# The decay product of a recurrent stage: one float32 row against three eight-bit parts on 97 rows

### What does this kernel compute?

```python
n, t, c = x.shape                                        # 16, 64, 128
R = (_time_interp(x, EPS_R) @ Wr.T + br).reshape(n, t, H, HS)    # H * HS = 1024 channels
K = (_time_interp(x, EPS_K) @ Wk.T + bk).reshape(n, t, H, HS)
V = (_time_interp(x, EPS_V) @ Wv.T + bv).reshape(n, t, H, HS)
w = jax.nn.relu(time_decay).reshape(1, 1, H, HS)
t_rem = (t - jnp.arange(1, t + 1, dtype=x.dtype)).reshape(1, t, 1, 1)   # 63, 62, ... 0
W = -w * t_rem
e = jnp.exp(jnp.clip(W + K, -20.0, 10.0))
past_attention = jnp.cumsum(e * V, axis=1)
past_energy = jnp.cumsum(e, axis=1)
eu = jnp.exp(jnp.clip(U.reshape(1, 1, H, HS) + K, -20.0, 10.0))
A = shift(past_attention) + eu * V
B = shift(past_energy) + eu
out = (jax.nn.sigmoid(R) * (A / B)).reshape(n, t, -1) @ Wo.T + bo
```

### Which lines change?

The decay row becomes three rows of bfloat16 values whose sum is the float32 value: the value rounded to eight significant bits, the rest rounded to eight, and what is then left. They lie on partitions 0, 64 and 96 of a tile of 97 partitions; all other rows are zero. The remaining times (whole numbers up to 63) are copied to bfloat16. The product then sums over 97 rows of bfloat16. POOL clears the tile, SP waits for that and loads the same row three times, POOL applies -relu to the whole tile and makes the parts by copies and subtractions. The tile has a new place of its own beside the old one.

```diff
-        decay_row = cb(NCH * P)[0:1]
+        decay_f = cb(NCH * P)[0:97]
+        decay_16 = cb(NCH * P // 2).bitcast(BF16)[0:97]
+        t_rem16 = sb("t_rem16", [P, S], BF16)
...
-            sp.dma_start(decay_row, decay).then_inc(s.decay_in, 16)
+            sp.wait_ge(s.decay_0, 1)
+            for r in (0, 64, 96):
+                sp.dma_start(decay_f[r:r + 1], decay).then_inc(s.decay_in, 16)
...
                 if n == 0:
-                    pe.wait_ge(s.gw_set, 2)
+                    pe.wait_ge(s.decay_set, 6)
                 pe.wait_ge(s.eu_done, n + 1)
-                mm(half(pA, h), decay_row[:, ch * P:(ch + 1) * P], rows(c("t_rem")[0:1], 8), start=False,
+                mm(half(pA, h), decay_16[:, ch * P:(ch + 1) * P], rows(t_rem16[0:97], 8), start=False,
                    skip_group_check=True).then_inc(s.w_psum, 1)
...
             last.then_inc(s.consts_set, 1)
+            g.memset(decay_f, 0.0).then_inc(s.decay_0, 1)
             pool.wait_ge(s.const_in, 16)
+            g.tensor_copy(t_rem16[:], c("t_rem"))
             pool.wait_ge(s.par_in, 16)
...
-            pool.wait_ge(s.decay_in, 16)
-            g.tensor_scalar(decay_row, decay_row, 0.0, -1.0, ALU.max, ALU.mult).then_inc(s.gw_set, 1)
+            pool.wait_ge(s.decay_in, 48)
+            g.tensor_scalar(decay_f, decay_f, 0.0, -1.0, ALU.max, ALU.mult).then_inc(s.decay_set, 1)
+            pool.wait_ge(s.decay_set, 1)
+            g.tensor_copy(decay_16, decay_f).then_inc(s.decay_set, 1)
+            for i, first in enumerate((64, 96)):
+
+                rest, part = decay_f[first:97], decay_16[first:97]
+                pool.wait_ge(s.decay_set, 2 + 2 * i)
+                g.tensor_tensor(rest, rest, part, ALU.subtract).then_inc(s.decay_set, 1)
+                pool.wait_ge(s.decay_set, 3 + 2 * i)
+                g.tensor_copy(part, rest).then_inc(s.decay_set, 1)
```

More of the change, by code:

```diff
@@ L210, in build_program @@
         s.w_in = [sem(f"w_in{j}") for j in range(4)]
+        s.decay_0 = sem("decay_0")
         s.decay_in = sem("decay_in")
+        s.decay_set = sem("decay_set")
         s.w_psum = sem("w_psum")
```

### What did one profiled run look like?

How to read it: one execution, slowest core, us unless ns; L and a number is a source line. 1 busy time by engine, 2 the same in 40 slices (tenths; PEclk the granted TensorE clock), 3 DMA queues, 4 the chain that set the end, 5 groups by cost and what they waited for, 6 DMA issues and landing times.

```text
span 383.0 us, 8710 instructions
## 1 busy us (share of the span) xinstructions
PE 328.0 (86%) x3639; PEld 193.1 (50%) x3639; DVE 280.3 (73%) x440; ACT 207.0 (54%) x341; POOL 84.9 (22%) x79
## 2 busy tenths in 40 slices
PE   5279699999998799999999988894796899999882
PEld 1122233333332267898888864441233477777671
DVE  2869777889899866886666664579772578898766
ACT  2985975698997633223323234548944245555431
POOL 3101343547666228000000000000001422332000
PEclk9756699999999999999999999897578899999997
DMA  5930000007697660000000000000000011220001
GB/s 165 402 151 0 1 1 2 0 0 110 93 208 98 153 219 2 3 2 3 3 3 2 2 2 2 1 0 2 0 0 0 0 24 31 39 31 3 2 3 56
DMA packets 31609, 17.40 MB, mean 45 GB/s; under 512 B 26321, under 2 KB 28625, under 8 KB 31442
## 3 DMA queue, kind: packets, MB, share of 16 engines
q1 hardware_dynamic: 31570, 16.84, 17.9%
HBM read 11.59 MB, written 5.24 MB: 44 GB/s over the span
## 4 chain that ended last, share of the span: by engine, by line
PE 63%; ACT 15%; DVE 13%; issue 7%; POOL 1%; DMA 1%; DVEq 0%; SPq 0%; ACTq 0%; POOLq 0%
PE psum L460 55%; PE psum L806 3%; PE psum L642 2%; PE psum L609 2%; DVE arena_b L1470 2%; ACT arena_b L1196 2%; ACT arena_b L1047 1%; ACT psum L1043 1%; ACT logg L990 1%; ACT arena_b L1033 1%; ACT arena_b L1027 1%; ACT psum L1038 1%; ACT arena_b L1149 1%; DVE arena_b L1700 1%; DMA const<-in_const 1%
## 5 line engine op out<-in xcount | busy, mean ns | idle before, releaser
L1290 POOL TENSOR_TENSOR arena_a<-arena_a,arena_b 128x1024 f32<-128x1024 f32 x15 | 31.8, 2121 | 62.7 <-DVE arena_b L1444 62.7
L460 PE MATMUL psum<-arena_b 64*64 64x9 f32 (+2 forms) x804 | 38.6, 290 | 1.5 <-ACT arena_b L1169 0.8
L1456 DVE TENSOR_TENSOR_SCAN arena_a<-arena_b,psum 128x512 f32<-128x512 f32 x32 | 37.4, 1206 | 0.4
L460 PE MATMUL psum<-arena_a 64*64 64x64 f32 (+2 forms) x1088 | 33.9, 245 | 0.3 <-DVE xn L1372 0.3
L460 PE MATMUL psum<-arena_a,xw 128*128 128x128 f32 x256 | 32.1, 279 | 1.4 <-ACT arena_a L1092 1.4
L460 PEld LDWEIGHTS psum<-arena_a,xw 128*128 128x128 f32 x256 | 29.9, 192 | 3.4 <-ACT arena_a L1092 2.4
L460 PEld LDWEIGHTS psum<-arena_a 64*64 64x64 f32 (+1 forms) x1088 | 21.7, 138 | 18.8 <-issue 9.6
L1325 POOL MEMSET arena_b<- 128x16 f32 x4 | 0.3, 126 | 135.9 <-DVE x L1731 135.9
L1742 DVE TENSOR_REDUCE small<-psum 128x16 f32<-128x1024 f32 x16 | 19.6, 1224 | 13.2 <-PE psum L460 12.7
L460 PEld LDWEIGHTS psum<-arena_b 64*64 64x64 f32 (+2 forms) x804 | 19.7, 138 | 17.8 <-issue 14.8
L460 PE MATMUL psum<-xc,logg 128*128 128x512 f32 x32 | 20.0, 708 | 10.0 <-DVE sq L1430 10.0
(11 more groups left out here) (230 smaller groups left out, 694.4 us busy)
## 6 DMA issues: line engine op xcount, KB each, us to landing
g_scratch<-arena_a SPq DMA_DIRECT2D x64, 64.0 KB, 2.3
logg<-in_rkvo SPq DMA_DIRECT2D x8, 256.0 KB, 4.3
xw<-in_xw SPq DMA_DIRECT2D x1, 2048.0 KB, 10.2
logg<-g_scratch SPq DMA_DIRECT2D x2, 1024.0 KB, 5.3
logg<-g_scratch SPq DMA_DIRECT2D x1, 2048.0 KB, 7.8
ffn_w<-in_ffn SPq DMA_DIRECT2D x1, 576.0 KB, 11.1
x<-in_xT SPq DMA_DIRECT2D x2, 256.0 KB, 3.2
arena_a<-in_ctxT SPq DMA_DIRECT2D x1, 512.0 KB, 5.8
```

What stands on the lines that cost most here:

```text
L460: return nc.tensor.matmul(o, l, r, start=start, stop=stop, **kw)
L1290: g.tensor_tensor(two, two, pairs[n % 3][:, :, HALF + 1:], ALU.add).then_inc(s.ab_done, 1)
L1456: return v_.tensor_tensor_scan(sums[n % 3][:, i * HALF:(i + 1) * HALF], pairs[n % 3][:, i, 0:HALF], scan_mask, 0.0, ALU.add, ALU.mult)
```

### What were the times without the change?

| | |
|---|---|
| median of 3 runs | 382.71 us (381.01 to 384.58) |
| the profiled execution | 384.82 us, its span 383.0 us, mean granted clock 0.919 |
| PE busy | 328.0 us, 86% of the span |
| DVE, ACT, POOL busy | 280.3, 207.0 and 84.9 us |
| recurrent stage, from the first decay product to the last divisor | about 27.8 to 130.5 us of the span |
| decay products | 32 passes for 16 products, 18.6 us busy |

### What was expected?

PE was taken to bound the kernel from 41.88 to 95.74; gains of 2.43 + 0.33 + 0.99 = 3.75 us took the median of 382.71 to 379.0 us. Its own range was 378.4 to 379.5, the full range 376.6 to 381.5.

### Did it help?

The edit saved 1.0% of the run time.

| | before | after |
|---|---|---|
| median of 19 runs each, same chip | 382.21 us | 378.71 us |
| profiled execution: its own time, its span | 384.82, 383.0 us | 379.75, 378.0 us |
| after / before, 95% interval | | 0.9896 [0.9874, 0.9917] |

What follows compares the result with a forecast made beforehand.

Steps and rivals of the forecast that it cites:

- Step (e): Before 41.88, ahead of the long PE piece: nothing gained, though three products become cheaper, since DVE is last there.
- the preparation: Loading and making the parts on SP and POOL: ready at 21.9 us, or 27.2 with slow copies, against 30.8; hidden.
- Step (a): Three whole box steps before 72.04: each falls from 7.86 to 7.05 us, gain 3 x 0.81 = 2.43 us.
- Step (b): The fourth box step, from 72.04: exp(K + W) and all behind it on ACT come 0.33 us earlier.
- (c): Three steps from 81.26 to 97.88: each falls from 5.54 to 5.21 us, gain 0.99 us.
- (d): Steps after 97.88: no gain, as ACT and DVE are last there.
- the ring of ACT and DVE: ACT's logarithm and exponentials with DVE's clip and divisor set steps from 97.88 at 5.21 us, with no decay product.
- The clock at the stage's beginning: Rival: upper clock level already there at 41.88, 376.1 us (chance 0.10), or 5.7 us later, 381.8 us (0.08).
- The falling clock: Rival: in steps from 78 on, PE's clock falls with the shorter product; two such steps make 386.6 us; chance 0.05.
- The eaten half: Rival: waits priced at nothing cost 0.5 us per box step, total gain 2.2 us, time 380.5 us; chance 0.13.

Runs made afterwards that it cites:

- the one-row kernel: The kernel after with only one of its 97 rows in the product, the two smaller parts left out: 379.59 us, ratio 0.9942.
- the small parts: The kernel after with the parts made from 8 rows of 128 columns in place of one row of 1024: 375.19 us, ratio 0.9816.
- V first: The small parts, with the V product of step 3 issued before the R product of step 1: 375.85 us, ratio 0.9834.
- the kernel with three loads: The kernel before with the clear, SP's wait, three transfers and -relu on 97 rows, without copies or subtractions, old product: 382.34 us, ratio 1.0017.

### Why was the prediction right, and where it was wrong?

**Step (e) and the preparation: wrong.** "Before 41.88 nothing" and "hidden at either bound" failed, and the prediction's own marker, "a start of the PE piece other than 41.9", says so: 44.59. Its working was right as far as it went: the parts were due by 30.8, forecast for 21.9, and there at 22.47. What was never asked is what POOL's 10.3 us of copies and subtractions do to the engine that runs beside them. The view that the prediction itself read names the victim: DVE is last before the stage, so what lengthens its rows counts as soon as it exceeds the 1.39 us that lie unused ahead of the logarithms. POOL idle did not mean free.

**Step (a), the box step: right in kind, one term mis-sized.** Predicted 0.34 + 0.96 + 1.91 + 3.84 = 7.05; measured 0.23 + 0.95 + 1.92 + 3.83 = 6.93. The term that is off by 0.11 is the decay product's 0.34, which holds 0.10 for a change of rows at its start. That price belongs to the one-row product (0.08 in the one-row kernel), and not to a step from 64 to 97 rows. V's 0.10 more, which the earlier trace rows seemed to give to that change, is no part of it either: V holds PE for 0.94 us after as well (95.68 to 96.62), ahead of a product of 97 rows. What sets it stays open. Three steps gave 2.77 in the place of 2.43. DVE did come close to being last, but less than forecast: it still waits 0.18 us for PE in each step after (the last row of its timeline above), so its bound is 6.75 and not 6.88. The forecast took ACT's box rectifier with 0.71, and from start to start it holds ACT for 0.58 (70.83 to 71.41).

**Step (b): too small.** 0.33 was forecast from 72.04 to the logarithm at 81.26; it became 0.68. Of these, 0.46 come at exp(K + W), which starts 0.70 behind the decay product (70.71 to 71.41) and not 0.83: the same rectifier. The other 0.22 come in the step from there to the logarithm (73.53 to 79.25, against 75.32 to 81.26), where PE is no longer last: it waits 0.23 us for ACT ahead of the decay product at 76.03, and 0.28 for DVE at 79.27. So part of the gain of (c) falls here already.

**Steps (c) and (d): right that the ring of ACT and DVE takes over, wrong on its length.** ACT's timeline after:

```profile
79.25 0.63 ACT L1053 ACTIVATE arena_b<-arena_b 128x512 f32<-128x512 f32 x1 [0.40 <-DVE arena_b L1487]
...
94.70 0.63 ACT L1053 ACTIVATE arena_b<-arena_b 128x512 f32<-128x512 f32 x1 [0.40 <-DVE arena_b L1487]
...
97.15 0.66 ACT L1049 ACTIVATE psum<-psum,der 128x512 f32<-128x512 f32 x1
97.73 0.68 ACT L1039 ACTIVATE arena_b<-psum,par 128x512 f32<-128x512 f32 x1
...
99.85 0.63 ACT L1053 ACTIVATE arena_b<-arena_b 128x512 f32<-128x512 f32 x1 [0.40 <-DVE arena_b L1487]
```

The period is 5.15 us in both stretches, not 5.21. Three steps give 1.17 in the place of 0.99, and the five after 97.88 give 0.33 in the place of nothing. The 0.06 are found at exp(K + W): it starts 0.58 behind the exponential ahead of it, where before it started 0.65 behind (100.33 to 100.98, the second in the earlier trace rows). Before, the decay product ended at 100.94, so the ring touched it after all; "holds no decay product" was too quick. That this wait makes up the 0.06 is argued from the two ends, not tested.

**The clock at the stage's beginning: a rival that came in half.** The rise stands near 47.6 in both traces (0.57 in the mean from 41.9 to 48.5 in either, so 0.9 us at the upper level), but the piece began 2.71 later, so PE worked 3.0 us at the lower level and not 5.7. From the piece's start to the first box step's decay product it took 5.32 us after and 6.59 before, so 1.27 of the late start came back. Whether that belongs to the change can't be said: the rise stood at 45.3 with the small parts and 46.2 with V first.

**The falling clock** did not come in the kernel after: 1.00 throughout from 48.5 to 131.8, though the V-first kernel shows that it can (0.50 from 118 to 120). **The eaten half** did not come either; the lost 2.7 us lie ahead of the stage and not in its waits.

**The sum.** +2.71 (late start) -1.27 (clock) -2.77 (a) -0.68 (b) -1.17 (c) -0.33 (d) = -3.51 us up to the last step of the stage, against the forecast -3.75, and -3.89 by the medians (382.21 to 378.32). The forecast was met by luck: what it missed against the change, 2.7, is about what it missed in its favour: 1.27 + 0.34 + 0.35 + 0.18 + 0.33 = 2.47. The 1.5 us behind the stage in the two traces are left out of this: the kernel with three loads runs the code of before there and shows 3.1 us less than before from the same logarithm on (379.8 - 123.83 = 256.0 against 259.05), with a granted clock of 0.97 against 0.88 from 280 to 320. So a difference of that size behind the stage comes without the change.

### What carries over to other kernels?

Work put on an idle engine is hidden only if it also leaves alone what runs beside it: look in the same microseconds for the engine that is last, and price each of its rows that falls beside the new work, not only the due time of the new result. Spread a vector over partitions before preparing it: POOL's time went with the columns of a row and not with the rows, so 8 rows of 128 columns took 4.1 us where one row of 1024 took 14.0, and left DVE's rows at most 0.11 us longer. When a forecast is met, compare the starts of a few events along the way; here one table showed errors that the total had hidden.

### What did the runs show of the hardware?

POOL's copies and two-operand subtractions of 1024 columns lengthened the DVE instruction that started behind them, whatever the number of rows: 1.22 us became 2.05 or 2.06 with a copy and 3.02 with a subtraction, 0.69 became 1.52 and 2.48. A DVE instruction that was already running kept its time (0.69 us from 12.12, with the copy from 12.13). The Trainium skill, "GPSIMD Engine Reference", 1. Specifications, says that the engine shares its SBUF interfaces with VectorE, with contention for DVE instructions in a two-port performance mode or with two SBUF inputs. The traces agree for the instructions with two inputs and put the sizes to it; the one with a single input (0.69 to 1.52) was lengthened too, and no run shows whether it ran in such a mode. In that section the Trainium skill sets no POOL instruction apart from another. The traces do: -relu, a POOL operation of one tensor and two constants, held DVE only near its start. What started 0.20 to 0.36 us behind it was longer (0.17 became 0.87 and 0.70), while the row at 10.86, with two inputs and with -relu running from 8.43 to 12.07, has its old 1.23. Why, no run here shows.

The bfloat16 product of 97 rows between float32 products held PE for 0.23 us where the float32 one of one row held it for 1.05. Behind it no price for the change of type shows: K takes 0.86 (81.40 to 82.26), as R did between two float32 products with its 0.85. Whether the 0.94 of V ahead of it holds one, no run separates. With one row the bfloat16 product takes 0.31, so the smaller product is the dearer one.
